# Attention of eight groups: probability transposes moved behind both key halves, and the last group written out

### What is the reference?

```python
def _L0_xattn_ref(hidden_states, key_value_states, attention_mask, position_bias, ln_weight, w_q, w_k, w_v, w_out):
    x = _rmsnorm(hidden_states, ln_weight)
    h_q = (x @ w_q.T).reshape(b, lq, H, DH)
    h_k = (key_value_states @ w_k.T).reshape(b, lk, H, DH)
    h_v = (key_value_states @ w_v.T).reshape(b, lk, H, DH)
    score = jnp.einsum('bqhd,bkhd->bhqk', h_q, h_k) + position_bias[None]
    score = jnp.where(m, score, -jnp.inf)
    score = jax.nn.softmax(score, axis=-1)
    score = jnp.where(m, score, 0.0)
    attn = jnp.einsum('bhqk,bkhd->bqhd', score, h_v).reshape(b, lq, H * DH)
    return hidden_states + attn @ w_out.T

def nf4_quant_dequant(w):            # w1, w2, w3 of the first feed-forward
    absmax = jnp.max(jnp.abs(flat), axis=1, keepdims=True)
    idx = jnp.searchsorted(bounds, flat / absmax)
    return (NF4_CODE[idx] * absmax).reshape(shape)
```

### What does the change do?

On TensorE the four projections of head h now stand together, followed by the transposes of head h-1, the scores of h, and the value product of h-1. ScalarE and VectorE are put in a matching order: bias, maximum and exponentials of h stand at the end of step h, the normalisation of h-1 behind three level steps of the next. The normalisation waits for both halves' exponentials, then does one reciprocal and one product of 128x8, and two products of 128x512 with a broadcast factor in place of eight of 128x128. The last group is a second copy of the loop's body, without the projections, copies, loads and weight splits for a group that does not follow. The waits of the splits and banks are renumbered for it; parts of that, in the loads of SyncE, the splits of GpSimd and the starting counts, are left out here.

```diff
+LAST = GROUPS - 1
+SPLITS_LAST = [(m, i) for m, i in SPLITS if m != "v" and i < GH]
+
+
+def over_groups(eng, body):
+
+    with eng.Fori(0, LAST) as g:
+        body(g)
+    body(LAST)
+
+
+def is_last(g):
+    return isinstance(g, int) and g == LAST
+
+
...
+    split_at_last = {u: n for n, u in enumerate(SPLITS_LAST)}
+
+    def split_done(g, m, i):
+        if is_last(g):
+            return (LAST + 1) * N_SP + split_at_last[m, i] + 1
+        return nth(N_SP, g, split_at[m, i])
+
+    def bank_done(g, n):
+        skipped = 4 if is_last(g) and n > pj_at["k", GH, 1] else 0
+        return nth(N_PJ, g, n) - skipped
...
-            with sp.Fori(0, GROUPS) as g:
+            def group(g):
                 load_qk(g, 1)
                 load_o(g, 0)
                 load_o(g, 1)
                 sp.wait_ge(s_biased, nth(2 * GH, g, -1))
                 sp.dma_start(bias_sb[:, :, :], pbias[g]).then_inc(s_bias, 16)
                 load_qk(g, 2)
-                load_v(g, 0)
-                load_v(g, 1)
+                if not is_last(g):
+                    load_v(g, 0)
+                if not is_last(g):
+                    load_v(g, 1)
                 load_qk(g, 3)
                 load_o(g, 2)
                 load_o(g, 3)
-                load_qk(g, GH)
-                load_v(g, 2)
-                load_v(g, 3)
+                if not is_last(g):
+                    load_qk(g, GH)
+                if not is_last(g):
+                    load_v(g, 2)
+                if not is_last(g):
+                    load_v(g, 3)
+
+            over_groups(sp, group)
...
-            with pool.Fori(0, GROUPS) as g:
-                for n, (m, i) in enumerate(SPLITS):
+            def group(g):
+                for n, (m, i) in enumerate(SPLITS_LAST if is_last(g) else SPLITS):
                     if n < GH:
                         load_nf4(g, n)
                     split(g, m, i)
+
+            over_groups(pool, group)
 
...
                 for h in (1, 2, 3):
-                    if h > 1:
-                        exps(h - 1)
                     evacuate("q", h, 0, g)
+                    nf4_signs(1)
                     evacuate("q", h, 1, g)
-                    nf4_signs(0 if h == 1 else 1)
+                    nf4_signs(3)
                     evacuate("k", h, 0, g)
-                    copy_probT(h - 1)
                     nf4_signs(2)
                     evacuate("k", h, 1, g)
-                    nf4_signs(2 if h == 1 else 0)
+                    copy_probT(h - 1)
+                    nf4_signs(1)
                     attn_high(h - 1)
-                    nf4_signs(4)
-                exps(3)
+                    exps(h)
+                    nf4_signs(1 if h == 1 else 0)
                 nf4_signs(1)
-                evacuate("q", GH, 0, g)
+                if not is_last(g):
+                    evacuate("q", GH, 0, g)
                 nf4_signs(2)
-                evacuate("q", GH, 1, g)
+                if not is_last(g):
+                    evacuate("q", GH, 1, g)
                 nf4_signs(1)
                 copy_probT(3)
-                evacuate("k", GH, 0, g)
+                if not is_last(g):
+                    evacuate("k", GH, 0, g)
                 nf4_signs(1)
                 attn_high(3)
-                evacuate("k", GH, 1, g)
+                if not is_last(g):
+                    evacuate("k", GH, 1, g)
                 nf4_signs(N_NF - level[0])
                 nf4_out(GH - 1)
+
+            over_groups(act, group)
...
                 def normalize(h):
+                    sums = rsum[:, h % 2, :]
+                    dve.wait_ge(s_exp, nth(2 * GH, g, 2 * h + 1))
+                    dve.reciprocal(sums, sums).then_inc(s_rsum, 1)
+                    dve.wait_ge(s_rsum, nth(2 * GH, g, 2 * h))
+                    dve.tensor_tensor(sums, sums, M.rowany[:, :], ALU.mult).then_inc(s_rsum, 1)
+                    dve.wait_ge(s_rsum, nth(2 * GH, g, 2 * h + 1))
                     for j in range(2):
-                        sums = rsum[:, h % 2, QUAD * j:QUAD * (j + 1)]
-                        dve.wait_ge(s_exp, nth(2 * GH, g, 2 * h + j))
-                        dve.reciprocal(sums, sums).then_inc(s_rsum, 1)
-                        dve.wait_ge(s_rsum, nth(4 * GH, g, 4 * h + 2 * j))
-                        dve.tensor_tensor(sums, sums, M.rowany[:, QUAD * j:QUAD * (j + 1)], ALU.mult).then_inc(s_rsum, 1)
-                        dve.wait_ge(s_rsum, nth(4 * GH, g, 4 * h + 2 * j + 1))
-                        for b in range(QUAD * j, QUAD * (j + 1)):
-                            last = dve.tensor_scalar(prob[:, h % 2, tile(b)], prob[:, h % 2, tile(b)],
-                                                     rsum[:, h % 2, b:b + 1], None, ALU.mult)
-                        last.then_inc(s_prob, 1)
+                        part = prob[:, h % 2, half(j)].rearrange("p (b k) -> p b k", b=QUAD)
+                        scale = rsum[:, h % 2, QUAD * j:QUAD * (j + 1)].unsqueeze(2).broadcast_to([P, QUAD, S])
+                        dve.tensor_tensor(part, part, scale, ALU.mult).then_inc(s_prob, 1)
 
...
                 nf4_levels(20)
                 for h in (1, 2, 3):
                     if h > 1:
-                        bias_and_max(h - 1)
+                        nf4_levels(3)
                         normalize(h - 1)
-                    nf4_levels(6 if h == 2 else 5)
+                        nf4_levels(5)
+                    else:
+                        nf4_levels(6)
+                    bias_and_max(h)
                     attn_low(h - 1)
-                    nf4_levels(2)
-                bias_and_max(3)
                 for t in range(4):
                     add_out(0, t)
                 normalize(3)
@@ -798,6 +843,8 @@
...
-                was = PJ_USES[n - 4]
+                was = PJ_USES[n - (8 if is_last(g) and m == "o" and h == 1 and j < 4 else 4)]
...
                     project("q", h, 0, g)
                     project("q", h, 1, g)
                     project("k", h, 0, g)
+                    project("k", h, 1, g)
                     transpose_probs(h - 1)
-                    project("k", h, 1, g)
+                    scores(h)
                     weigh_values(h - 1)
-                    scores(h)
                 for t in range(NB):
                     project_out(0, t)
-                project("q", GH, 0, g)
-                project("q", GH, 1, g)
+                if not is_last(g):
+                    project("q", GH, 0, g)
+                if not is_last(g):
+                    project("q", GH, 1, g)
                 transpose_probs(3)
-                project("k", GH, 0, g)
+                if not is_last(g):
+                    project("k", GH, 0, g)
                 weigh_values(3)
-                project("k", GH, 1, g)
+                if not is_last(g):
+                    project("k", GH, 1, g)
                 for t in range(NB):
                     project_out(1, t)
+
+            over_groups(pe, group)
 
 
 def load_gptq(sp, tiles, arrived, gq, gs, gz, t, u):
```

More of the change, by code:

```diff
@@ L533, in load_qk @@
             def load_qk(g, h):
-                sp.wait_ge(s_wlo, nth(N_SP, g, split_at["k", h - 2] if h > 2 else split_at["k", h + 2] - N_SP))
+                if h > 2:
+                    sp.wait_ge(s_wlo, split_done(g, "k", h - 2))
+                else:
+                    sp.wait_ge(s_wlo, nth(N_SP, g, split_at["k", h + 2] - N_SP))
                 sp.dma_start(raw_qk[:, h % 2, :, :].rearrange("p m n -> p (m n)"), wqk0[g * GH + h]).then_inc(s_raw_qk[h % 2], 16)
             def load_o(g, h):
-                sp.wait_ge(s_wlo, nth(N_SP, g, split_at["o", h - 2] if h >= 2 else split_at["o", h + 2] - N_SP))
+                if h >= 2:
+                    sp.wait_ge(s_wlo, split_done(g, "o", h - 2))
+                else:
+                    sp.wait_ge(s_wlo, nth(N_SP, g, split_at["o", h + 2] - N_SP))
                 sp.dma_start(raw_o[:, h % 2, :], wo0[g * GH + h]).then_inc(s_raw_o[h % 2], 16)
@@ L580, in split @@
                     reader, count = (pj_at[m, i - 1, 1] if i > 1 else pj_at[m, GH, 1] - N_PJ), g * 32 + 16 * (i // 2 + 1)
-                pool.wait_ge(s_pj, nth(N_PJ, g, reader))
+                pool.wait_ge(s_pj, bank_done(g, reader))
                 pool.wait_ge(arrived, count)
@@ L584, in split @@
                 pool.tensor_copy(dst, src).then_inc(s_whi, 1)
-                pool.wait_ge(s_whi, nth(N_SP, g, split_at[m, i]))
+                pool.wait_ge(s_whi, split_done(g, m, i))
                 pool.sem_inc(s_turn, 1)
@@ L626, in _, with group @@
             act.dma_start(M.nf4_dq[:, tail], nraw[:, GH - 1, 0:NFTAIL]).then_inc(s_nout[GH - 1], 16)
-            with act.Fori(0, GROUPS) as g:
+            def group(g):
                 level = [0]
@@ L702, in _ @@
             for s, n in ((s_oadd, N_O), (s_biased, 2 * GH), (s_max, 2 * GH), (s_prob, 2 * GH),
```

(13 more changed lines are left out.)

### What does the profiler show before the change?

How to read it: one execution, slowest core, us unless ns; L and a number is a source line. 1 busy time by engine, 2 the same in 40 slices (tenths; PEclk the granted TensorE clock), 3 DMA queues, 4 the chain that set the end, 5 groups by cost and what they waited for, 6 DMA issues and landing times. The chain is left out here.

```text
span 1608.5 us, 25990 instructions
## 1 busy us (share of the span) xinstructions
PE 1485.9 (92%) x7484; PEld 1233.2 (77%) x7484; DVE 1195.0 (74%) x2342; ACT 839.3 (52%) x1949; POOL 446.3 (28%) x425
## 2 busy tenths in 40 slices
PE   4879999999999999999999996999988999699999
PEld 3657887878878878878788785888766788577777
DVE  7588898798888888887997887222564886878843
ACT  5276476575665664764755754231324887133221
POOL 4322332334143233223332420000005554033300
PEclk9999999999999999999999997999999999899999
DMA  4411310301212112103003103120003442143201
GB/s 167 174 38 42 99 46 20 111 33 57 74 52 76 43 46 85 59 20 109 36 26 105 39 7 111 59 60 17 1 3 106 101 97 68 37 113 106 64 14 40
DMA packets 72637, 102.91 MB, mean 64 GB/s; under 512 B 13648, under 2 KB 39632, under 8 KB 72528
## 3 DMA queue, kind: packets, MB, share of 16 engines
q1 hardware_dynamic: 63920, 84.73, 17.3%
q0 software_dynamic: 2560, 8.39, 1.9%
q10 hardware_dynamic: 6080, 8.98, 1.5%
HBM read 86.15 MB, written 13.83 MB: 62 GB/s over the span
## 5 line engine op out<-in xcount | busy, mean ns | idle before, releaser
L204 DVE SCALAR_TENSOR_TENSOR ncode<-nsign,ncode 128x512 f32<-128x512 bf16 (+1 forms) x462 | 381.0, 825 | 58.7 <-ACT nsign L642 27.8
L642 ACT ACTIVATE nsign<-nnorm 128x512 bf16<-128x512 f32 x480 | 285.9, 626 | 88.3 <-DVE ncode L204 80.4
L1626 PE MATMUL pj<-xT_hi,wT_hi 128*128 128x512 f32 x352 | 141.9, 403 | 15.6 <-DVE wT_lo L1530 7.9
L584 POOL CAST qk_hi<-raw_qk 128x512 fp32r<-128x512 f32 x64 | 46.5, 727 | 387.6 <-PE pj L820 373.2
L1628 PE MATMUL pj<-xT_hi,wT_lo 128*128 128x512 f32 x352 | 138.1, 392 | 0.0
L1627 PE MATMUL pj<-xT_lo,wT_hi 128*128 128x512 f32 x352 | 138.0, 392 | 0.0
L650 ACT ACTIVATE prob<-prob,nmax 128x128 f32<-128x128 f32 x256 | 99.2, 389 | 52.6 <-DVE nmax L747 52.6
L818 PE MATMUL pj<-cT_hi,qk_hi 128*128 128x512 f32 x264 | 110.5, 418 | 0.3 <-ACT V L614 0.2
L773 DVE SCALAR_TENSOR_TENSOR acc<-pj,tg,acc 128x512 f32<-128x512 f32 x128 | 93.2, 744 | 21.2 <-PE pj L820 21.2
L818 PE MATMUL pj<-v_hi,cT_hi 128*128 128x512 f32 x256 | 101.3, 396 | 6.9 <-ACT V L614 6.9
L818 PE MATMUL pj<-xT_hi,qk_hi 128*128 128x512 f32 x264 | 104.3, 395 | 3.0 <-POOLq L594 1.8
(11 more groups left out here) (216 smaller groups left out, 3601.0 us busy)
## 6 DMA issues: line engine op xcount, KB each, us to landing
raw_qk<-in_wqk SPq DMA_DIRECT2D x32, 512.0 KB, 4.5
nraw<-in_nf_src POOLq DMA_DIRECT2D x32, 256.0 KB, 4.1
raw_o<-in_wo SPq DMA_DIRECT2D x32, 256.0 KB, 2.7
raw_v<-in_wv SPq DMA_DIRECT2D x32, 256.0 KB, 4.5
nf_dq<-nraw ACTq DMA_DIRECT2D x32, 256.0 KB, 2.1
raw<-nf_dq SPq DMA_DIRECT2D x32, 256.0 KB, 3.2
raw_first<-in_gq SPq DMA_DIRECT2D x18, 256.0 KB, 2.7
k1d_hi<-k_dram SPq DMA_DIRECT2D x32, 128.0 KB, 2.7
```

Of the source, the lines that this page charges most:

```text
L204: return dve.scalar_tensor_tensor(code, sign, float(NF4_CODE[k + 1]), code, op0=ALU.min, op1=ALU.max)
L584: pool.tensor_copy(dst, src).then_inc(s_whi, 1)
L642: act.activation(nsign[:, k % 4, :], nnorm[:, c % 2, :], ACT.Sign, bias=-nf4_threshold(lev)).then_inc(s_nsign, 1)
L1626: pe.matmul(bank, hi, M.xT_hi[:, k, half(j)], start=(k == 0), stop=False)
```

### How fast was the old version?

| | |
|---|---|
| median of 3 runs | 1608.96 us (1607.86 to 1610.46) |
| the profiled execution: time, span | 1610.18 us, 1608.5 us |
| busy: TensorE, VectorE, ScalarE, GpSimd | 1485.9, 1195.0, 839.3, 446.3 us |
| 600 to 800 us: TensorE, VectorE busy | 196.91, 171.57 of 200 us |
| 900 to 1000 us: TensorE, VectorE busy | 83.14, 82.88 of 100 us |

### What did the forecast say?

The prediction took TensorE to bound the loop. It summed 17 us from the order and 5 us from the last group to a 22 us gain, less a possible small cost: 1588 us, between 1576 and 1602 us.

### What happened to the run time?

Change in run time: +0.4%.

The changed kernel took 1616.49 us (median of 4 runs, 1614.14 to 1616.79) against 1609.71 us before (4 runs, 1607.86 to 1611.18): a ratio of 1.004, with a 95% interval from 1.0022 to 1.0057. It is slower, by some 7 us.

What follows compares the result with a forecast made beforehand.

Steps and rivals of the forecast that it cites:

- the old wait: TensorE's transposes waiting for normalised probabilities: 3 us a group, at most 24 us over eight groups, should go.
- I charge 0.3 us for each of 24 such places, 7 us: Scores on TensorE waiting for ScalarE's copy of the second key half, behind sign steps: 7 us come back.
- The forecast's rival: Second key half's copy late behind a sign step by about 1.6 us in 24 places, 38 us; near 1625 us; slower 0.06.
- The last group, 5 us: Last group drops four projections, 10.9 us of TensorE; with a 3.11 us sign-step wait gone, 5 us counted as gain.
- The broadcast normalisation, nearly neutral: Two products at about 0.68 us against two times 0.88 us for four small ones, off TensorE's path; nearly neutral.
- 17 us for the order: New order on TensorE: of 24 us of waits for probabilities, 7 us come back and 17 us are kept.

### Why was the prediction wrong?

The forecast was 1588 us (1576 to 1602); the kernel took 1616.5 us.

**The main cause.** The 4-bit rounding runs as sign steps on ScalarE and level steps on VectorE. On ScalarE the change puts six sign steps among the copies of head 1's queries and keys, where two stood before. A sign step waits for the level step four before it, and VectorE is just then preparing the next chunk of the rounding, so the key copy comes late and the scores on TensorE wait for it: 3.85 us in a typical group, 7.7 us in the first, 2.2 us in the last, 33.8 us over all with 0.8 us ahead of the first group. With four of these six moved behind the key copies, in the steps of heads 1, 2 and 3, and nothing else changed, the kernel took 1581.4 us. With only the change's sign places for head 1 put into the kernel before, it took 1637.5 instead of 1609.7 us; there it was the probability copy, behind the same sign steps, that TensorE waited for. Both directions are shown.

**Moving the transposes should take away the old wait, for normalised probabilities: right.** That wait, 23.8 us in the whole attention before, is absent after the change. With the sign steps moved behind the key copies a smaller wait for probabilities, 11.3 us, came back. The forecast took the wait alone, 24 us, for the most that could be won. It left out that matmuls ran slow after the old wait too, some 1.3 us more in the last group.

**The step that failed: "I charge 0.3 us for each of 24 such places, 7 us".** The forecast let 7 us come back because the scores would wait for a key copy standing behind sign steps, in three steps of each of eight groups. The danger was named at the right place, but it was spread as a small even tax. It is one large wait a group, where VectorE's chunk preparation falls, and the slow matmuls after it come on top. By the profiled trace the waits alone were 33 us in eight places, not 7 us in 24, against 24 us of old waits. The forecast's rival, 1.6 us in 24 places or 38 us, came near the sum, but by luck: it too had the delay small and in every step. The trace of the kernel before could have warned; this is its ScalarE, around head 1's second key copy (`kT`) in the last group (`nsign` is a sign step, `ncode` a level step, idle time before in brackets):

```profile
898.92 0.60 ACT L614 ACTIVATE kT<-pj 128x512 f32<-128x512 f32 x1 [0.61 <-PE pj L820]
899.42 0.62 ACT L642 ACTIVATE nsign<-nnorm 128x512 bf16<-128x512 f32 x1
902.74 0.63 ACT L642 ACTIVATE nsign<-nnorm 128x512 bf16<-128x512 f32 x1 [2.70 <-DVE ncode L204]
```

The 2.70 us wait is already there, but behind the key copy, where TensorE did not wait for it. The change put the copy behind it.

The Trainium skill, "TensorE: Matmul & The Clock Gate", section "Architectural detail: the array is 16× 32×32, not 1× 128×128", states that ScalarE and VectorE are strict first-in, first-out. The changed kernel's trace agrees: a key copy whose input was ready at 456.3 us began at 460.37 us, right behind a sign step that itself had waited for VectorE.

**The last group, 5 us: a little small.** With the last group alone written out in the kernel before, the time fell by 7.4 us and the group from 109.7 to 102.8 us. In the whole change the group became 4.6 us shorter; 2.2 us of the scores' wait lie in it. Of the 10.9 us of dropped projections not all could be won, as the forecast had said: without them TensorE waited about 4 us for the last low parts of the attention, which stand behind four level steps on VectorE.

**The broadcast normalisation, nearly neutral: not settled.** On VectorE it is not neutral: its reciprocals and products took 92.1 us in the attention before and 55.9 us after. What that is worth in time is open, since no run had the normalisation alone. Order and normalisation, together with the better sign places, gave some 21 us: 1602.3 us with the last group alone written out, 1581.4 us with all of the change and four sign steps a head moved back. The forecast was 17 us for the order; how the 21 us divide among the three is not shown.

**Left open.** The level steps beside that key copy took 1.21 us each while GpSimd split weights, against 0.68 us where GpSimd stood idle; how much of the sign steps' wait is due to that, and not to the chunk preparation, no run separates. More sign buffers, which would loosen sign steps from level steps, were not tried. The medians differ by 6.8 us and the profiled spans by 3.8 us; the traces place 2.2 us of that in the attention.

### What carries over to other kernels?

Two engines that hand a stream of small steps back and forth (here signs and levels, four buffers deep) are locked together: an operation placed among the steps of the one inherits the delays of the other. Before an urgent copy is moved in an in-order queue, look in the trace for the waits of what will stand ahead of it, also those that cost nothing today. When a wait moves on to the next step after one repair, apply the same repair to all steps before giving up the theory.

### What did the runs show of the hardware?

After these waits TensorE did not go on at its old pace. Eight score matmuls took 1.05 us in most places of the changed kernel, but 1.45 and 1.91 us after the 3.85 us wait. From the start of the scores to the value product 3.61 us pass there (461.00 to 464.61), with a granted clock of 0.60, against 2.22 us with a granted clock of 1.00 where nothing waited (442.89 to 445.11, in the run with four sign steps a head moved behind the key copies). So the 3.85 us wait cost about 5.2 us, an estimate from these two stretches. In the last group of the changed kernel, after a wait of 4.05 us, matmuls of 512 columns start 0.43 us apart (965.11 to 969.80) instead of 0.23 us. The granted clock there is 0.50, the lower of its two levels of 1.2 and 2.4 GHz. The old wait had such a price too: in the last group of the kernel before, TensorE waited 2.56 and 0.53 us with four transposes in between, the granted clock from 913.6 to 918.2 us was 0.65, and six projection matmuls took 2.70 us (915.47 to 918.17) instead of 1.36.

VectorE was slower in these stretches beside GpSimd's splitting of weights. Two broadcast products of the normalisation took 1.29 us at 433.11 us in the changed kernel, while GpSimd stood idle, and 2.36 us at 458.84 us in the run with four sign steps a head moved behind the key copies, while GpSimd worked. Five level steps took 6.06 us at 456.44 us in the changed kernel, beside GpSimd, and a single one 0.68 us at 935.00 us, with GpSimd idle. That the one is due to the other was not isolated.
